# Cross-attention steps: both turnings together with the inverse sums between them, values last

**Profile.** One profiled execution on the slowest core, in us unless ns is written; L12 is line 12 of the kernel. 1 busy time (PEld: TensorE's weight loads), 2 busy tenths in 40 slices (PEclk: granted clock), 3 DMA queues, 4 the chain that ended last, 5 costly groups with the idle time before them and its releaser, 6 DMA issues. The chain is left out here.

```text
span 1127.1 us, 17605 instructions
## 1 busy us (share of the span) xinstructions
PE 1010.0 (90%) x6496; PEld 647.8 (57%) x6496; DVE 656.0 (58%) x1348; ACT 449.2 (40%) x1074; POOL 193.8 (17%) x221
## 2 busy tenths in 40 slices
PE   9989999879997988899998999776998999996677
PEld 7835666457764456665445666443543566646565
DVE  5526664652234233437976687477796766473775
ACT  2327663332224123223327655323323766456221
POOL 1200000320003000003550000210354000053100
PEclk9999999899999999999999999896999999997879
DMA  8350000300013400111240000400125000000000
GB/s 275 94 175 1 1 1 2 103 1 1 1 57 146 150 1 1 49 46 42 64 130 1 1 1 1 137 1 0 46 71 198 1 1 1 1 5 1 1 5 15
DMA packets 43583, 51.61 MB, mean 46 GB/s; under 512 B 12203, under 2 KB 37611, under 8 KB 43243
## 3 DMA queue, kind: packets, MB, share of 16 engines
q1 hardware_dynamic: 43499, 50.49, 14.1%
HBM read 49.96 MB, written 0.52 MB: 45 GB/s over the span
## 5 line engine op out<-in xcount | busy, mean ns | idle before, releaser
L909 DVE TENSOR_REDUCE small<-bank 128x1 f32<-128x512 f32 x192 | 119.1, 682 | 34.3 <-PE bank L794 34.3
L794 PE MATMUL bank<-ctx_keys,q_area 64*128 64x512 f32 x384 | 96.9, 620 | 7.4 <-ACT work L946 4.8
L829 PE MATMUL bank<-q_area,ctx_rows 128*64 128x256 f32 x768 | 93.5, 385 | 1.8 <-ACT q_area L934 1.8
L370 POOL TENSOR_TENSOR small<-small 128x1 f32<-128x1 f32 x48 | 27.3, 569 | 389.5 <-DVE small L361 389.5
L901 DVE COPY q_area<-bank 128x512 f32<-128x512 f32 x96 | 65.9, 687 | 27.0 <-PE bank L804 27.0
L946 ACT ACTIVATE head_w<-bank,small 128x512 f32<-128x512 f32 x96 | 65.5, 693 | 35.3 <-DVE small L909 35.3
L946 ACT ACTIVATE work<-bank,small 128x512 f32<-128x512 f32 x96 | 65.4, 692 | 33.1 <-DVE small L909 33.1
L934 ACT COPY q_area<-bank 128x512 f32<-128x512 f32 x96 | 56.1, 585 | 51.4 <-PE bank L804 50.9
L829 PEld LDWEIGHTS bank<-q_area,ctx_rows 128*64 128x64 f32 x768 | 51.4, 136 | 31.6 <-issue 8.8
L868 POOL COPY head_w<-small 128x256 f32<-128x256 f32 x48 | 19.2, 399 | 273.9 <-DVE small L877 273.9
L615 PE MATMUL bank<-work,head_w 128*96 128x512 f32 x128 | 59.8, 592 | 0.0
(11 more groups left out here) (344 smaller groups left out, 2034.1 us busy)
## 6 DMA issues: line engine op xcount, KB each, us to landing
head_w<-in_L_Wqc SPq DMA_DIRECT2D x32, 224.0 KB, 2.5
out_w<-in_L_Wo SPq DMA_DIRECT2D x3, 2048.0 KB, 8.6
layer_w<-in_L0f_Wgu SPq DMA_DIRECT2D x2, 1760.0 KB, 11.5
layer_w<-in_L3f_W SPq DMA_DIRECT2D x3, 1024.0 KB, 10.0
layer_w<-in_L2f_W SPq DMA_DIRECT2D x3, 704.0 KB
ctx_rows<-in_ctx SPq DMA_DIRECT2D x4, 512.0 KB, 8.0
layer_w<-in_L1a_Wq SPq DMA_DIRECT2D x1, 2048.0 KB, 10.5
out_w<-in_L1a_Wo SPq DMA_DIRECT2D x1, 2048.0 KB, 13.8
```

The source lines that it names most:

```text
L370: pool.tensor_tensor(c.small[:, 44 + t:45 + t], c.small[:, 40 + t:41 + t], c.small[:, 0:1], ALU.pow).then_inc(c.ln[1], 1)
L794: mm = pe.matmul(c.bank[2 * (p % 2) + odd][:, :], q_all[lo:lo + DC, b, 4 * m:4 * m + 4].rearrange("p j s -> p (j s)"), c.ctx_keys[lo:lo + ...
L829: mm = pe.matmul(c.bank[6][DC * odd:DC * odd + DC, 0:2 * P], rows[:, b, k], probs_t[b % 2][:, k, odd].rearrange("p m n -> p (m n)"), start ...
L909: dve.tensor_reduce(neg_max[:, 4 * i + u:4 * i + u + 1], c.bank[u][:, :], AX.X, ALU.max, negate=True).then_inc(maxed, 1)
```

**Starting point.**

| what | us |
|---|---|
| median of three runs (lowest, highest) | 1129.94 (1129.62, 1132.8) |
| the profiled execution's own time | 1128.84 |
| its span | 1127.1 |
| PE busy in it | 1010.0 (90%) |
| DVE busy | 656.0 (58%) |
| ACT busy | 449.2 (40%) |
| PE matmuls of the scores (line 794), idle before them | 96.9, 7.4 |
| PE matmuls of the values (line 829), idle before them | 93.5, 1.8 |

**Reference program.**

```python
q_big = rope(einsum('bshk,hkq->bshq', (hidden_q @ Wq.T).reshape(B, S, H, K), w_kc_q))
kv_r = rope(kv_c)
q_r = jnp.einsum('bshq,hqr->bhsr', q_big, W_qr)
k_r = jnp.einsum('bld,hdr->bhlr', kv_r, W_kr)
scores = jnp.einsum('bhsr,bhlr->bhsl', q_r, k_r)
attn = jax.nn.softmax(scores, axis=-1)
ctx_c = jnp.einsum('bhsl,bld->bhsd', attn, kv_r)
ctx_lat = jnp.einsum('bhsd,hkd->bhsk', ctx_c, w_kc_kv)
return ctx_lat.transpose(0, 2, 1, 3).reshape(B, S, H * K) @ Wo.T
```

**Modification.** On TensorE the second half's turning and the inverse sums come ahead of the values; the sums now come ahead of that turning. VectorE copies the second half's turned probabilities before it normalises, and ScalarE copies the inverse sums before the turned probabilities. No instruction is added or left out.

```diff
@@ TensorE
                 if projection_at(i) is not None:
                     project(projection_at(i))
+                if 1 <= i <= BATCH:
+                    spread_sums(i - 1)
+                    turn(2 * i - 1)
                 if 2 <= i <= BATCH + 1:
                     value(i - 2)
-                if 1 <= i <= BATCH:
-                    turn(2 * i - 1)
-                    spread_sums(i - 1)
@@ VectorE
+                if 1 <= i <= BATCH:
+                    copy_turned(2 * i - 1)
                 if 2 <= i <= BATCH + 1:
                     normalise(i - 2)
-                if 1 <= i <= BATCH:
-                    copy_turned(2 * i - 1)
@@ ScalarE
                 if 1 <= i <= BATCH:
+                    copy_spread(i - 1)
                     copy_turned(2 * i - 1)
-                    copy_spread(i - 1)
```

**After the run.** The edit cost 3.8% of the run time.

| | before | after |
|---|---|---|
| median (lowest to highest) | 1131.37 (1129.62 to 1133.15, 4 runs) | 1172.47 (1168.96 to 1174.62, 4 runs) |
| ratio, 95% interval | | 1.038 (1.0345 to 1.0415) |
| profiled execution, its span | 1128.84, 1127.1 | 1174.62, 1172.8 |

The change costs 41.1 us by the medians; their quotient is 1.0363, which lies inside the interval of the ratio. The first question is where. The next two fences show the three cross-attention stages, each from its first scores to the start of its last projection, of the kernel before and then of the kernel after. The columns are the stretch, its length, the busy time of each engine with its number of instructions, the granted clock of TensorE, the DMA share and GB/s.

What follows compares the result with a forecast made beforehand. TensorE was taken to bound the kernel where the change acts. Losses of 25, 5, 6 and 4 us, less 1 us for the filling steps, gave 39 us and a forecast of 1169 us, range 1157 to 1181 us.

Steps and rivals of the forecast that it cites:

- an ordinary step pays about 0.7 us: Ahead of TensorE's second turning: 0.7 us idle waiting for ScalarE's copy, twelve steps per stage, 25 us over three stages.
- the sums wait behind the projection: In three projection steps per stage: sums wait for VectorE's addition out of their bank, 0.42 + 0.14 us, together 5 us.
- the turning of the normalised rows waits for the normalisation: In three steps per stage: this turning directly follows the values and waits for their normalisation, 0.67 us, together 6 us.
- layer 2's weight sums on VectorE: In layer 2: 1.61 us of sums begin after the later normalisation and push back the next maxima, estimated 4 us.
- the filling steps: Steps without values, turnings already together: the sums now hide some of the wait, 1 us less.
- The argument for no loss: Earlier copies free buffers, TensorE's 9 us of waits before scores and values vanish, about 1121 us; faster 0.03, within 0.3% 0.04.
- slack under the modelled ends: In TensorE's turnings: part of the way to not slower, the modelled ends hide slack; no size of its own.

**Why the prediction was right.**

The main cause of the measured loss is that the second turning of a step writes the same two PSUM banks as the first and must wait until ScalarE and VectorE have copied the first one's result out. Before the change, 1.95 us of value matmuls into another bank stood in between and covered that wait; after it only 0.3 us of sums do. This makes up about 26 us of the loss of 41; most of the rest are two further waits in the projection steps and in the steps after them, given below. TensorE's waits for ScalarE's copy rose from 2.0 to 28.2 us in the whole execution, and an ordinary step from 6.06 to 6.84 us. With the values put back between the turnings, and VectorE's copy behind its normalisation with them, the step took 6.07 us again; with the copies placed earlier and the values left last it took 6.32.

The Trainium skill, "Perfetto Trace Analysis", section "Matmuls", has independent groups of matmuls rotate through different PSUM banks, so that one group's copy out overlaps the next group's matmuls. The trace agrees: with values into bank 6 between the turnings there was no gap, without them 0.74 us. The Trainium skill, "PSUM — Partial Sum Buffer", section "Engine vs sequencer instructions", says that matmuls start in program order. The trace agrees: the values, which need nothing from this step's scores, stood behind the waiting turning for those 0.74 us.

Point by point, with the forecast total of 1169 us against 1172.47 measured (39 us of loss against 41.1):

- That an ordinary step pays about 0.7 us, in twelve steps per stage, 25 us: the mechanism held. The step pays 0.78, of which 0.74 is the wait, but only eleven steps per stage pay it; layer 2's longer waits are counted below. In the last step with turnings there are no new scores, so ScalarE has no exponentials ahead of its copy and no gap is seen. 33 x 0.78 = 25.7 us; that the two errors cancel is luck.
- That the sums wait behind the projection for VectorE's addition, 5 us: nine waits of 0.60, 5.5 us, and 0.64 us per projection step, 5.8 us in nine.
- That the turning of the normalised rows waits for the normalisation, 0.67 us each, 6 us: the wait itself is 0.60 in each of nine steps, as the turning began 0.06 us after the normalisation and not 0.14. Such a step grew by 7.88 - 6.28 = 1.60 us, which leaves 0.82 beside the 0.78 of the copy, so this term was undersized; nine times 0.82 is 7.4 us.
- That layer 2's weight sums on VectorE now begin later and push back the next maxima, estimated at 4 us: this step missed, in its mechanism and its size. The sums began 0.50 us after the step's scores before the change and 0.53 us after it, and the maxima 2.11 and 2.14 us after them (in the first of four such steps; two others moved by 0.02 us, one by 0.48). The maxima had been late all along, and the values had covered it. Without that cover the second turning waits 1.67, 1.72, 1.46 and 1.00 us in four steps of layer 2 instead of 0.74, together 2.9 us more. Adding a wait of the inverse sums for GpSimd (0.37 us) and taking off a wait that was there before (0.64 us) leaves 2.6 us. The stages say nearly the same: layer 2's grew by 15.7 us. Layers 0 and 3 do the same steps as each other; layer 0's stage after the change took 124.96 us and layer 3's before it 112.05, both at a granted clock of 1.00, so the common growth is 12.9 us and 2.8 us are left for layer 2's own work.
- That the filling steps (the second of each stage, with turnings but no values yet) win 1 us in all, as the sums now hide some of their wait: in layer 2 the time from the first turning to the next scores fell from 2.99 to 2.78 us. In layers 0 and 3 one of the two executions ran part of this step at a lower clock, so 0.2 us each, 0.6 together, is an estimate from layer 2.
- The argument for no loss, that earlier copies free buffers and the waits before scores and values vanish, did not come true: the waits of the scores for ScalarE stayed at 4.8 us, and the last values' wait of 1.8 us for a copy gave way to one of 2.1 us for the normalisation. Nor did slack under the modelled ends give the time back: an ordinary step grew by 0.78 us where 0.7 was forecast.

With the measured sizes the sum is 25.7 + 5.8 + 7.4 + 2.8 - 0.6 = 41.1 us, against 41.6 us by which the stages grew. That it equals the difference of the medians to the tenth is chance, as the 2.8 is itself what was left over of a stage. The forecast total came within 2.1 us of the loss partly because its errors had both signs: the turning of the normalised rows was 1.4 us too low, layer 2's work 1.2 us too high.

**What to carry to other kernels.**

Where one engine fills a bank twice in a step, count what stands between the two fills: it must last as long as the other engines need to come to the copy and do it, with all that their own order puts ahead of it. Independent work was worth more in that place here than at the end of the step. A pipeline's filling or draining step can have the proposed order already, and its gap in the trace before the change shows the wait. Its size was too small here: with nothing between the turnings the filling step waited 0.68 us and an ordinary step 0.96, with the inverse sums between them 0.46 and 0.74.

**What was not expected of the hardware.**

The granted clock in the opening of the program, ahead of the first cross-attention scores, differs between executions of kernels that do the same work there. With the values put back between the turnings, the profiled execution reached its first cross-attention scores at 92.47 us instead of 79.45. The windows of its opening and, in the second fence, one of the kernel before (the stretch, its length, the busy time of PE, PEld, DVE, ACT and POOL with their numbers of instructions, the granted clock of TensorE, the DMA share and GB/s):

```profile
0.00:15.00 15.00, 13.12 (x52) 10.13 (x52) 3.90 (x14) 2.50 (x6) 0.46 (x7) 0.88 0.91 262
15.00:35.00 20.00, 20.00 (x74) 16.01 (x73) 5.99 (x18) 2.16 (x9) 3.01 (x2) 0.50 0.68 191
```

```profile
15.00:35.00 20.00, 20.00 (x137) 16.70 (x136) 13.51 (x39) 4.94 (x18) 3.37 (x2) 1.00 0.75 234
```

TensorE was busy for the whole 20 us in both, yet at clock 0.50 (1.2 GHz) it did 74 matmuls and at 1.00 it did 137. It had been busy for 13.12 of the 15 us ahead, with 0.90 us of idleness in one piece that a DMA ended at 10.90 us; from about 11.4 us on its matmuls took longer, a group of four (line 250) 2.02 us that took 1.08 in the kernel before, which had no such wait there. Whether that wait made the clock fall was not settled. The other executions of the kernel with the values put back were not traced; its fastest took 1136.38 us, so its median of 1143.32 may hold such stretches beside the 7.75 us that its three cross-attention stages took above the kernel before (1127.28 us beside it). In the other direction, the gaps of 0.74 us that the change brought into most steps of those stages lowered no clock in the first of them: it was 1.00 over its 124.96 us.
